# A new opening for a self-attention kernel: what VectorE, GpSimd, ScalarE and the DMA queue do before and during the first row group

**Trace summary.** The page is one execution under the profiler, slowest core; times in us unless marked ns, Lnnn a source line. Parts: engine busy times, 40 slices in busy tenths (PEclk is TensorE's granted clock), DMA queues, the critical chain, the costliest instruction groups (busy, mean ns, idle before and its releaser), DMA issues.

```text
span 434.0 us, 7018 instructions; the slowest of 8 cores (431.7 to 434.0 us)
## 1 busy us (share of the span) xinstructions
PE 403.6 (93%) x2222; PEld 204.1 (47%) x2222; DVE 366.1 (84%) x628; ACT 287.8 (66%) x621; POOL 137.1 (32%) x150
## 2 busy tenths in 40 slices
PE   3967979999999999999999999999999999999971
PEld 0213435444445445455454545455455555665541
DVE  3888975788988989999999999999786998548886
ACT  1727896886877786877867777766767876535500
POOL 4555642221313131322223122344153444323200
PEclk9996999999999999999999999999999999999995
DMA  7608994344443444435354452777887788735405
GB/s 217 183 1 128 170 147 79 62 76 72 75 72 69 78 75 72 85 62 96 60 89 74 72 97 50 126 126 129 240 161 137 127 146 145 122 69 96 83 0 193
DMA packets 34581, 45.16 MB, mean 104 GB/s; under 512 B 15792, under 2 KB 15856, under 8 KB 34544
## 3 DMA queue, kind: packets, MB, share of 16 engines
q0 software_dynamic: 18144, 33.04, 44.7%
q1 hardware_dynamic: 16400, 11.67, 10.5%
HBM read 6.42 MB, written 2.10 MB: 20 GB/s over the span
## 4 chain that ended last, share of the span: by engine, by line
PE 62%; DVE 19%; issue 7%; ACT 5%; DMA 4%; POOL 0%; SPq 0%; DVEq 0%; ACTq 0%; POOLq 0%
PE ps L972 28%; PE ps L1004 27%; DVE cacc L763 4%; DMA store<-xt 3%; ACT e_ring L568 3%; PE ps L986 2%; DVE weight L783 2%; DVE keep L642 2%; DVE t_ring L743 2%; DVE el_ring L751 2%; PE ps L978 2%; DMA xl<-xTl 1%; DVE stats L614 1%; ACT eh_ring L564 1%; DVE store L905 1%
## 5 line engine op out<-in xcount | busy, mean ns | idle before, releaser
L452 POOL DMA_DIRECT2D zsum<-e_ring x126 | 109.2, 889 | 251.2 <-ACT e_ring L568 225.3
L743 DVE SCALAR_TENSOR_TENSOR t_ring<-ps,shift 128x512 f32<-128x512 f32 x128 | 87.9, 688 | 38.7 <-PE ps L972 28.3
L972 PE MATMUL ps<-xh 128*128 128x512 f16 (+3 forms) x288 | 105.5, 367 | 6.3 <-issue 2.5
L544 ACT ACTIVATE store<-ps,nbias 128x512 f32<-128x512 f32 x128 | 86.7, 679 | 31.4 <-DVE weight L783 28.9
L972 PE MATMUL ps<-xl,xh 128*128 128x512 f16 (+3 forms) x288 | 105.4, 367 | 0.0
L564 ACT ACTIVATE eh_ring<-t_ring 128x512 f16<-128x512 f32 x128 | 80.5, 629 | 37.4 <-DVE t_ring L743 24.9
L972 PE MATMUL ps<-xh,xl 128*128 128x512 f16 (+3 forms) x288 | 105.2, 366 | 0.0
L751 DVE TENSOR_TENSOR el_ring<-e_ring,eh_ring 128x512 f16<-128x512 f32 x128 | 90.2, 705 | 11.8 <-ACT e_ring L568 11.0
L1004 PE MATMUL ps<-el_ring,xTh 128*128 128x512 f16 x256 | 97.0, 379 | 0.0
L1004 PE MATMUL ps<-eh_ring,xTl 128*128 128x512 f16 x256 | 97.0, 379 | 0.0
L1004 PE MATMUL ps<-eh_ring,xTh 128*128 128x512 f16 x256 | 97.0, 379 | 0.0
(11 more groups left out here) (107 smaller groups left out, 278.8 us busy)
## 6 DMA issues: line engine op xcount, KB each, us to landing
zsum<-e_ring POOLq DMA_DIRECT2D x126, 256.0 KB, 3.3
store<-xt SPq DMA_DIRECT2D x8, 512.0 KB, 11.1
store<-xq SPq DMA_DIRECT2D x4, 512.0 KB, 9.9
out<-store SPq DMA_DIRECT2D x8, 256.0 KB, 2.2
xh<-xTh SPq DMA_TRANSPOSE x6, 4.0
xl<-xTl SPq DMA_TRANSPOSE x6, 3.8
w1T<-w1t SPq DMA_DIRECT2D x1, 64.0 KB, 11.6
w2T<-w2t SPq DMA_DIRECT2D x1, 64.0 KB, 11.1
```

The costliest lines, as they stand in the source:

```text
L452: nc.gpsimd.dma_start(zsum[:, z_copy[v], cols(tile.blk)], e_ring[:, v % E_SLOTS, :], accum_op=ALU.add).then_inc(z_added[v % E_SLOTS], 16)
L544: nc.scalar.activation(store[:, tile.o % EXP_SLOTS, :], ps[:, tile.bank, :], ACT.Exp, bias=nbias[:, n:n + 1], scale=float(2.0 ** (-2 * XS) ...
L743: nc.vector.scalar_tensor_tensor(t_ring[:, tile.v % EXPONENTS, :], ps[:, tile.bank, :], float(2.0 ** (-2 * XS)), shift[:, cols(tile.blk)], ...
L972: last = nc.tensor.matmul(wide(ps[:, slot, new:]), a[:, tile.row, k, :], channels(c, k, tile.blk * TPB + len(kept), TPB - len(kept)), star ...
```

**Timings so far.**

- time, median of 3: 436.15 us (435.95 to 436.32)
- profiled execution: time / span of its slowest core: 435.88 / 434.0 us
- spans of the 8 cores: 431.7 to 434.0 us
- PE busy: 403.6 us (93%)
- DVE busy: 366.1 us (84%)
- ACT busy: 287.8 us (66%)
- POOL busy: 137.1 us (32%)
- chain that ended last: PE 62%, DVE 19%, issue 7%, ACT 5%, DMA 4%

**Reference program.**

```python
mu = jnp.mean(x, axis=1, keepdims=True)            # x: (4, 256, 64, 64) f32
var = jnp.var(x, axis=1, keepdims=True)
x_norm = (x - mu) * jax.lax.rsqrt(var + EPS)
x_flat = x_norm.reshape(B, C, H * W)               # (4, 256, 4096)
correlation = jnp.einsum('bcn,bcm->bnm', x_flat, x_flat)
attn = jax.nn.softmax(correlation, axis=-1)
context = jnp.einsum('bcm,bnm->bcn', x_flat, attn).reshape(B, C, H, W)
s = jnp.mean(context + x, axis=(2, 3))
h = jax.nn.relu(s @ w1.T + b1)
cw = jax.nn.sigmoid(h @ w2.T + b2)
out = x + gamma * (context * cw[:, :, None, None])
```

**Modification.** Blocks are prepared in the order 4, 0, 1, 5, 2, 6, 3, 7, and the first row group now follows that order too. Ahead of the flag VectorE takes only statistics. GpSimd adds EPS, takes the power and refines the roots for the first three blocks (in chunks of 1, 1, 1, 2 and 3 blocks instead of 2 each); ScalarE normalises three blocks instead of two. xh of every block comes by DMA transpose of xTh; xl of the first two blocks by matmuls of xTl with the identity. The low differences xTl of blocks 2 to 7 (in order of preparation) go from GpSimd to VectorE, later in the order of work. The shift is widened block by block during the first row group, and three of its four blocks are transposed by DMA. One score tile is issued ahead of the flag; the sums of the last block of x and their copy move into the first row group. The search, which doesn't run here, becomes a loop.

```diff
@@ tile_order @@
-    turn(prepared[0])
-    turn(prepared[1])
+    columns = [b for i in range(QB) for b in (i, QB + i)]
     for g in range((NT - QT) // GROUP):
-        for q, blk in enumerate(b for i in range(QB) for b in (i, QB + i)):
+        for blk in columns if g else block_order(NB):
...
+    BY_ACT = 3
+        CHUNKS = [0, 1, 2, 3, 5, 8]
+        POOL_ROOTS = 3
         def prepares(tile):
             if tile.o is None or tile.o >= PER_GROUP or tile.t != GROUP - 1:
                 return 0
-            i = tile.o // GROUP + 4
-            return i if i < NB else 0
+            i = tile.o // GROUP + BY_ACT
+            return i if BY_ACT < i < NB else 0
@@ sync @@
-            wait_apart(sp, (shifts_final, 1))
-            for i in range(2, NB):
+            for i in range(NB):
                 n = prepared[i] * TPB
                 wait_apart(sp, (xTh_done, i + 1))
                 sp.dma_start_transpose(xh[...], xTh[...]).then_inc(xh_across[i], 16)
-                wait_apart(sp, (xTl_done, i + 1))
+                if i < 2:
+                    continue
+                if i - 1 < QB:
+                    wait_apart(sp, (wide_done, i))
+                    sp.dma_start_transpose(shift[...], s_wide[:, i - 1]...).then_inc(shift_across[i - 2], 16)
+                wait_apart(sp, (xTl_done, TPB * (i + 1)))
                 sp.dma_start_transpose(xl[...], xTl[...]).then_inc(xl_across[i - 2], 16)
@@ gpsimd @@
-            power(0)
-            power(1)
+            for n in range(POOL_ROOTS):
+                guarded(n)
+                power(n)
+                roots(n)
             low_transposed(0)
-            power(2)
+            guarded(3)
             power(3)
-            low_transposed(1)
-            low_transposed(2)
-            low_transposed(3)
-            for tile in tiles[TURNED:]:
+            low_transposed(1, range(0, 2))
+            guarded(4)
+            low_transposed(1, range(2, TPB))
+            power(4)
+            for tile in tiles:
                 if tile.v in z_copy:
                     add_sums(tile)
-                if prepares(tile):
-                    low_transposed(prepares(tile))
@@ scalar @@
-            for i in range(2):
-                normalise(i)
-            for tile in tiles[:TURNED]:
-                if tile.t == 0:
-                    high_transposed(place[tile.row])
-                high(tile)
-            high_transposed(2)
-            high_transposed(3)
+            normalise(0)
+            high_transposed(0)
+            normalise(1)
+            high_transposed(1)
+            normalise(2)
+            low(0)
+            high_transposed(2)
...
+            low(1)
+            act.wait_ge(wide_ps, 1)
+            nc.scalar.copy(shift[:, cols(0)], ps[:, MIN_BANK, :]).then_inc(shift_done, 1)
             act.wait_ge(shifts_final, 1)
-            for i in range(QB):
-                shifts(i)
@@ vector, ahead of the flag @@
-            for i in range(2):
+            for i in range(NB):
                 statistics(i)
-            for i in range(2):
                 variances(i)
-            guarded(0)
-            for i in range(2, NB):
-                statistics(i)
-                ... roots and offset of the first two blocks
+            dve.wait_ge(ag_done, NB)
             nc.vector.tensor_reduce(vmin[:], mv[:, :, 1], AX.X, ALU.min).then_inc(vmin_done, 1)
-            for tile in tiles[:TURNED]:
-                low_channels(tile)
...
             nc.vector.tensor_scalar(flag[:], low[:], VAR_SAFE, None, ALU.is_lt).then_inc(flag_done, 1)
-            inverse_roots(2, NB)
-            normalise(2)
-            normalise(3)
@@ vector, behind the flag @@
-            for i in range(QB):
-                ... widening of all four shifts
+            widen(0)
+            widen(1)
+            wait_apart(dve, (xTl_done, TPB * 2))
+            low_transposed(2)
+            inverse_roots(POOL_ROOTS, chained)
+            normalise(BY_ACT)
             waiting = None
-            for k in range(TURNED, TILES + LAG + 2):
+            for k in range(TILES + LAG + 2):
                 ... sub, low_part and add_context as before
+                if k == GROUP:
+                    widen(2)
+                if k == 2 * GROUP:
+                    inverse_roots(POOL_ROOTS + 1, chained)
+                    widen(3)
                 if tile is not None and prepares(tile):
                     normalise(prepares(tile))
+                if tile is not None and tile.o is not None and tile.t == GROUP - 1 and BY_ACT < tile.o // GROUP + BY_ACT <= NB:
+                    low_transposed(tile.o // GROUP + BY_ACT - 1)
@@ tensor @@
-            for i in range(4):
+            for i in range(NB - 2):
                 sums_x(i)
-            for tile in tiles[:TURNED]:
-                turned(tile)
-            for i in range(4, NB):
-                last = sums_x(i)
-            last.then_inc(xs_ps, 1)
+            turned_low(0)
+            sums_x(NB - 2)
             pe.wait_ge(vmin_done, 1)
             nc.tensor.matmul(ps[0:1, MIN_BANK, 0:P], vmin[:], identf[:], start=True, stop=True).then_inc(vminT, 1)
+            scores(tiles[0])
             wait_apart(pe, (flag_done, 1))
...
-            for k in range(TURNED, TILES + LAG):
+            turned_low(1)
+            scores(tiles[1])
+            turned_shifts()
+            for k in range(GROUP, TILES + LAG):
+                if k == 3 * GROUP + 1:
+                    sums_x(NB - 1).then_inc(xs_ps, 1)
```

More of the change, by code:

```diff
@@ L140, in attention_gate_kernel @@
     by_v = [tile for tile in tiles if tile.v is not None]
-    turns = [tile for tile in tiles if tile.kind == "turn"]
     others = [tile for tile in tiles if tile.o is not None]
@@ L190, in attention_gate_kernel @@
         weight = sb("weight", [P, N], F32)
+        s_wide = weight[:, 0:QB * BLK // 2].bitcast(F16).rearrange("p (i t j) -> p i t j", i=QB, t=TPB)
+        found = cacc[:].rearrange("p k n -> p (k n)").bitcast(F16).rearrange("p (t k j) -> p t k j", t=NT, k=CH)
         zsum = sb("zsum", [P, Z_COPIES, NQ], F32)
@@ L221, in attention_gate_kernel @@
         rs = sb("rs", [P, NT], F32)
-        offset = sb("offset", [P, 2 * TPB], F32)
+        offset = sb("offset", [P, BY_ACT * TPB], F32)
+        negm = sb("negm", [P, TPB], F32)
         d1 = sb("d1", [P, NT], F32)
@@ L279, in attention_gate_kernel @@
         pow_done = sem("pow_done")
-        rs_done = sem("rs_done")
+        rs_pool = sem("rs_pool")
+        pchain = sem("pchain")
         norm_act = sem("norm_act")
@@ L287, in attention_gate_kernel @@
         xrow_done = sem("xrow_done")
-        xh_done = sem("xh_done")
         xl_done = sem("xl_done")
-        xh_across = [sem(f"xh_across{i}") for i in range(2, NB)]
+        xh_across = [sem(f"xh_across{i}") for i in range(NB)]
         xl_across = [sem(f"xl_across{i}") for i in range(2, NB)]
@@ L294, in attention_gate_kernel @@
         turned_ps = sem("turned_ps")
+        wide_ps = sem("wide_ps")
+        shift_across = [sem(f"shift_across{i}") for i in range(1, QB)]
         shift_done = sem("shift_done")
@@ L302, in attention_gate_kernel @@
         mx_chain = sem("mx_chain")
+        mx_roots = sem("mx_roots")
         mx_norm = sem("mx_norm")
@@ L354, in prepares, with chunk @@
                 return 0
-            i = tile.o // GROUP + 4
-            return i if i < NB else 0
+            i = tile.o // GROUP + BY_ACT
+            return i if BY_ACT < i < NB else 0
         def normalised(i):
-            return (norm_act, i + 1) if i < 2 else (norm_done, i - 1)
+            return (norm_act, i + 1) if i < BY_ACT else (norm_done, i - BY_ACT + 1)
+        def chunk(n):
+            return slice(CHUNKS[n] * TPB, CHUNKS[n + 1] * TPB)
         def added(v):
@@ L407, in _ @@
                 sp.dma_start_transpose(xh[:, n:n + TPB].rearrange("p t k j -> p (t k) j"),
[L408 to L409 removed]
+                                       xTh[:, n:n + TPB, :].rearrange("p t c -> p (t c)")).then_inc(xh_across[i], 16)
+                if i < 2:
+                    continue
+                if i - 1 < QB:
+                    wait_apart(sp, (wide_done, i))
+                    sp.dma_start_transpose(shift[:, cols(i - 1)].rearrange("p (t j) -> p t j", t=TPB),
+                                           s_wide[:, i - 1].rearrange("p t j -> p (t j)")).then_inc(shift_across[i - 2], 16)
+                wait_apart(sp, (xTl_done, TPB * (i + 1)))
                 sp.dma_start_transpose(xl[:, n:n + TPB].rearrange("p t k j -> p (t k) j"),
@@ L433, in _, with guarded, roots, low_transposed @@
                                     pattern=[[-1, P]], channel_multiplier=1).then_inc(consts, 1)
+            def guarded(n):
+                pool.wait_ge(ag_done, CHUNKS[n + 1])
+                s = chunk(n)
+                nc.gpsimd.tensor_scalar(ve[:, s], mv[:, s, 1], EPS, None, ALU.add).then_inc(ve_done, 1)
             def power(n):
                 pool.wait_ge(ve_done, n + 1)
```

(172 more changed lines are left out.)

6 lines of the change are left out of this document (2 added, 4 removed).

**Outcome.** New time over old: 1.0143, so slower.

The changed kernel took 442.11 us (median of 4 runs, 441.40 to 443.61), the kernel before 436.07 us (435.95 to 436.32): a ratio of 1.0143, 95% interval 1.0129 to 1.0156, or 6.04 us more. The profiled execution is the slowest of the four, so its span is 7.5 us over the span of before.

The account below looks back on a forecast made before the run. After its opening the kernel was taken as bound by TensorE; an opening some 6 us earlier, less waits of some 5 and 4 us, put the eighth block 2 us later, near 67: 438.0 us, range 432.0 to 442.5.

Parts of the forecast that it names:

- the one that was named: VectorE's order: low differences move there from GpSimd, behind subtractions that wait for scores, and two steps later than before.
- The step that failed: TensorE behind its first wait: two tiles with their contexts, 5.5 us by 2.75 each.
- The two waits: TensorE waits some 5 us before the fourth block, with four score tiles done, and some 4 us before the seventh.
- The fourth block: Its low part, transposed in 3.8 us, was to land near 42 us.
- the fifth: Fifth block on TensorE: two tiles with contexts and the moved token sums bring it to about 50 us.
- the eighth: Eighth block's scores on TensorE: start near 67 us against 64.73 before, 2 us lost.
- the forecast's 37.9: VectorE's sum from 26.3 us through widenings, differences, roots, normalisations, subtractions and a low part, ahead of the fourth block's transpose.
- The flag: End of the opening: flag written at about 24.6 us instead of 27.7.
- The strongest way to the other side: Differences run without GpSimd beside them, ahead of TensorE; new waits shrink to one or two us: 431 us.

**Why the prediction had the direction right and the size wrong.**

Forecast was a loss of about 2 us (438.0 us, range 432.0 to 442.5); measured were 442.11 us, 6.04 us more than before.

- The main cause of the loss is the one that was named: the low differences of the later blocks stand on VectorE behind subtractions, a low part and a normalisation, so the transposed low parts come late and TensorE waits 6.98 us ahead of the fourth block and 3.83 us ahead of the seventh (5.6 to 7.6 and 3.6 to 3.9 us on the eight cores). With these differences back on GpSimd alone the kernel took 436.53 us, the time of before within its interval; with them left on VectorE but one tile earlier, ahead of the subtraction (with the widenings of the shift and one set of roots), 435.40 us. Either engine will do; the place in its order decides.
- The step that failed is the time of TensorE's work behind the waits. The forecast put the two tiles behind the first wait and their contexts at 5.5 us, 2.75 us each, as read from the trace of before, where they ran at full clock. But TensorE came out of its first wait at half clock: 0.43 us from one matmul to the next instead of 0.216, for 12 matmuls, and so did 8 behind the second: 2.5 and 1.7 us. These 4.2 us are missing in the sum; with matmuls whose result nothing reads put into the two waits, which kept the granted clock at 1.00, the kernel took 438.86 us, 3.25 less. The trace of before held the warning: after its own pause ahead of 37.16 us the first matmuls took 0.63 us each instead of 0.38.

```profile
37.16 0.63 PE L972 MATMUL ps<-xh 128*128 128x512 f16 x1
...
40.76 0.38 PE L972 MATMUL ps<-xh 128*128 128x512 f16 x1
```

- The two waits were forecast as some 5 and some 4 us; the first was 6.98 us. TensorE reached it with six score tiles done, not four, since the third block's low part landed before it was needed; it was 7.9 us ahead of the kernel before at that point, and by the eighth block it was 7.3 us behind.
- The fourth block was expected near 42 and came at 43.24 us, the fifth at 50 and came at 52.95, the eighth near 67 and came at 71.99. Of the 5.0 us missing at the end, the half clock is 4.2. The flag came 1.4 us later than forecast on this core, of which VectorE made up 1.2 by shorter steps than counted: the difference ended at 38.12 us, against the forecast's 37.9. The transpose of the fourth block's part then landed after 4.91 us, where the median of before, 3.8, had been counted; why it took longer stays open.
- The flag was expected 3.1 us earlier. Over the eight cores it comes at 22.8 to 26.1 us against 25.8 to 27.6, so about 3 us earlier at the middle; but on the core that ends last it is 26.01 against 27.60, only 1.6 us. There VectorE had its statistics done at 21.8 us and then waited 2.57 us for GpSimd, which does the roots of three blocks one after the other, one and a half differences and the power of two more blocks, before it adds EPS to the last three.
- The strongest way to the other side, that the differences run ahead of TensorE because GpSimd no longer runs beside them, did not come about. They did run faster, 1.22 us for a block instead of 2.1 on GpSimd, but their start was set by what stood ahead of them.
- The transposes of the shift, which the forecast did not count, cost nothing that showed: without them, but with three copies on ScalarE in their place, the kernel took 444.23 us, and the fourth block's low part still took 4.6 us to land; the copies held up the exponentials ahead of the difference by 1.6 us. The token sums, now behind the first wait, stand 2.0 us in the way in the trace; put into the wait they gave 441.07 us, a gain of about 1 us that is not clear of the noise.

**What to carry to other kernels.**

Work that feeds a later transfer should not stand in an engine's order behind work that waits for the engine which that transfer feeds: look for the chain score, subtraction, difference, transpose, score, and move the difference ahead of the wait, even at the price of a short wait of its own. When a forecast puts an idle gap of several microseconds into TensorE, price the first matmuls behind it at half clock (here 12 and 8 of them), and look in the trace for what an earlier gap cost. A start that is earlier by some microseconds is worth only what the next late buffer leaves of it.

**What the runs showed of the hardware.**

On the slowest core the two waits lowered TensorE's clock differently. Behind 6.98 us of idleness the first matmul already ran at half clock, 1.2 GHz, and full clock, 2.4 GHz, was back behind 12 matmuls. Behind 3.83 us the first three ran at full clock and the clock fell only then, at 65.8 us, for some 3.3 us; a clock that is high at the end of a wait can still fall while work goes on. The length of the wait alone did not decide it: on another core of the same execution, and on five of the eight, the first matmul behind a second wait of as much (3.67 to 3.83 us) already ran at half clock.

```profile
60.82 0.58 PE L1007 MATMUL ps<-xh 128*128 128x512 f16 x1 [3.83 <-DMA xl<-xTl]
```

VectorE and GpSimd held each other up when both worked on float32 tiles in SBUF. Beside a difference on GpSimd, four normalising instructions took 3.26 us in the kernel before and 2.14 us with the differences put back on GpSimd; alone they took 1.37 to 1.38 us in both. The difference on GpSimd took 3.05 us beside those 2.14 us of normalising, and 2.55 us later in the same run with no normalising beside it. The Trainium skill, "SBUF — State Buffer", in the section on the two separate sides, says that GpSimd and certain instructions of VectorE take turns at a shared pair of ports, for a whole instruction at a time; these numbers agree. It didn't decide here: a block's difference took 0.9 us less on VectorE (1.22 against 2.13 us on GpSimd in the kernel before), and the place in the order lost more.

On GpSimd a multiplication of 128 x 4 numbers took 0.20 us and a power of as many 1.04 us, so that one set of roots of a block, eight instructions one after the other, took some 3 us, each block behind the last.
